# Six places of a six-block Perceiver kernel reordered: first V products, expert split, tail of V, products at norms

**Profile.** One profiled execution on the slowest core, in us unless ns is written; L12 is line 12 of the kernel. 1 busy time (PEld: TensorE's weight loads), 2 busy tenths in 40 slices (PEclk: granted clock), 3 DMA queues, 4 the chain that ended last, 5 costly groups with the idle time before them and its releaser, 6 DMA issues.

```text
span 2636.4 us, 59485 instructions
## 1 busy us (share of the span) xinstructions
PE 2589.4 (98%) x21016; PEld 2189.4 (83%) x21016; DVE 1958.3 (74%) x3862; ACT 1871.4 (71%) x6854; POOL 1276.7 (48%) x2225
## 2 busy tenths in 40 slices
PE   8998999999999999999999999999999998999998
PEld 6876999888888888888888888888888885799997
DVE  8875866578777787777877787777777776655655
ACT  2214444388888888888888888888888886444553
POOL 4433111265566655666556665565655653222222
PEclk9999999999999999999999999999999999999999
DMA  9995443667666666666666666666666653555452
GB/s 387 390 343 213 180 180 144 156 165 177 169 157 168 155 163 167 165 160 157 172 165 162 157 163 166 161 164 165 154 168 164 169 127 120 201 182 188 178 189 72
DMA packets 132443, 473.32 MB, mean 180 GB/s; under 512 B 31144, under 2 KB 31272, under 8 KB 124848
## 3 DMA queue, kind: packets, MB, share of 16 engines
q1 hardware_dynamic: 124896, 456.14, 59.9%
q10 hardware_dynamic: 7248, 13.37, 1.4%
HBM read 244.47 MB, written 17.30 MB: 99 GB/s over the span
## 4 chain that ended last, share of the span: by engine, by line
PE 96%; DVE 1%; DMA 1%; ACT 1%; issue 0%; POOL 0%; SPq 0%; DVEq 0%; POOLq 0%; ACTq 0%
PE PB L644 21%; PE PB L671 15%; PE PB L659 14%; PE PB L679 14%; PE PB L747 7%; PE PB L762 7%; PE PB L455 7%; PE PB L606 6%; PE PB L619 3%; PE PB L496 1%; ACT EE L928 1%; PE PB L553 1%; PE PB L503 1%; DMA WA<-in_l0a 0%; DMA WF<-in_l0f 0%
## 5 line engine op out<-in xcount | busy, mean ns | idle before, releaser
L928 ACT ACTIVATE EE<-PB,small 128x256 f32<-128x256 f32 x3136 | 1442.5, 481 | 205.6 <-DVE small L1299 191.8
L1299 DVE TENSOR_REDUCE small<-PB 128x2 f32<-128x512 f32 x1568 | 1031.8, 683 | 355.5 <-PE PB L671 355.4
L928 ACT ACTIVATION_READ_ACCUMULATOR EE<-PB,small 128x1 f32 x3136 | 663.8, 212 | 0.0
L1563 POOL TENSOR_TENSOR VS<-V,small 128x128 f32<-128x128 f32 x784 | 319.1, 407 | 702.5 <-DVE small L1305 694.5
L644 PE MATMUL PB<-CTX,WKV 128*128 128x256 f32 x4704 | 625.0, 283 | 0.0
L644 PEld LDWEIGHTS PB<-CTX,WKV 128*128 128x128 f32 x4704 | 588.6, 190 | 0.1
L671 PEld LDWEIGHTS PB<-QS,STK 128*128 128x128 f32 x3136 | 469.0, 190 | 125.6 <-issue 82.7
L671 PE MATMUL PB<-QS,STK 128*128 128x256 f32 x3136 | 555.6, 289 | 8.7 <-ACT EE L928 5.8
L659 PE MATMUL PB<-WKV,CTX 128*128 128x512 f32 x1584 | 432.0, 395 | 0.8 <-DVE V L1295 0.8
L679 PE MATMUL PB<-EE,VS 128*32 128x256 f32 x6272 | 379.5, 382 | 1.3 <-POOL VS L1563 1.2
L659 PEld LDWEIGHTS PB<-WKV,CTX 128*128 128x128 f32 x1584 | 273.0, 190 | 36.7 <-DVE V L1295 1.2
(11 more groups left out here) (210 smaller groups left out, 2530.6 us busy)
## 6 DMA issues: line engine op xcount, KB each, us to landing
STK<-KHL SPq DMA_DIRECT2D x1568, 128.0 KB, 2.5
RW<-in_l1f SPq DMA_DIRECT2D x32, 2048.0 KB, 8.0
AR<-in_ctx SPq DMA_DIRECT2D x49, 1024.0 KB, 8.2
RAW<-in_ctx SPq DMA_DIRECT2D x98, 512.0 KB, 3.7
WF<-in_l0f SPq DMA_DIRECT2D x17, 2304.0 KB, 8.6
V<-v_scr SPq DMA_DIRECT2D x64, 256.0 KB, 2.9
v_scr<-RAW ACTq DMA_DIRECT2D x49, 256.0 KB, 7.2
RW<-in_l1a SPq DMA_DIRECT2D x1, 4096.0 KB, 12.7
```

Source lines behind the costliest of these rows:

```text
L928: m = e.activation(EE[:, b, s, :], bank(2 * (k % 2) + half, 256 * (s % 2), 256), ACT.Exp, bias=nm[:, b, s:s + 1], accum_out=su[:, b, s:s + 1])
L1299: e.tensor_reduce(nm[:, k % RING, 2 * half:2 * half + 2], bank(2 * (k % 2) + half).rearrange("p (s i) -> p s i", s=2), axis=AX.X, op=ALU.m ...
L1563: e.tensor_tensor(VS[:, b, :].rearrange("p (s d) -> p s d", s=4), V[:, t % 4, 128 * c:128 * c + 128].rearrange("p (s d) -> p s d", s=4), r ...
```

**Timings so far.**

| | before |
|---|---|
| time, median of 3 runs | 2639.12 us |
| the profiled execution | 2638.13 us |
| its span | 2636.4 us |
| PE busy | 2589.4 us (98%) |
| DVE busy | 1958.3 us (74%) |
| ACT busy | 1871.4 us (71%) |
| chain that ended last: PE | 96% |
| PE's idle time charged to ACT's first split of the context (L455) | 9.8 us, once |
| to ACT's Q copy (L496) | 4.1 us, once |
| to DVE's norms (L430) | 2.7 us, three times |

**Task.**

```python
def _layernorm(x, axis=-1, eps=1e-05): ...        # (x - mean) / sqrt(var + eps), no scale
# x: (1, 256, 512), ctx_1024: (1, 25088, 512), all float32
    def _L0_xattn_ref(x1, x2, W, b):
        part1 = jnp.einsum('bld,ed->ble', x1, W1)
        part2 = jnp.einsum('bld,ed->be', x2, W2) / x2.shape[1]      # the mean of the context, projected
        return part1 + part2[:, None, :] + b
    x = x + _L0_xattn_ref(_layernorm(x), ctx_1024, ...)
    x = x + _L0_attn_ref(_layernorm(x), ...)    # 16 heads, window of 128, causal
    x = x + _L0_ffn_ref(_layernorm(x), ...)     # 16 experts + 1 shared, hidden 384, top 4
    x = x + _L1_xattn_ref(_layernorm(x), ctx_1024, ctx_1024, ...)   # 16 heads, softmax over the 256 queries (axis=1)
...
    x = x + _L1_attn_ref(_layernorm(x), ...)    # rolled by 64, blocks of 128
    x = x + _L1_ffn_ref(_layernorm(x), ...)     # 8 experts of 2048, top 2, then a norm
    return x
```

**Patch.** V's weights are loaded in two halves, and group 2 and group 5 of the context ahead of the pairs they belong to; PE runs 16 products of the identity by itself before the first V product, and ACT splits group 2 in two pieces. `W0` is loaded ahead of the last four pairs of the context (45 to 48), not behind them. The first expert's split (`split0(0, 0)` on ACT) moves from ahead of the first attention to behind its third Q, K copy. The last four late V tiles are projected later, with two parts in some steps. The product by `WO` begins with the two chunks that DVE copies, while ACT copies the others. ACT takes half of the rolled copy. Identity products are issued at three norms. Some bias and V additions of DVE move behind other work.

```diff
+LATE_V = {
+    763: [(128, 0)], 765: [(128, 1)], 767: [(128, 2)], 769: [(129, 0), (129, 1)], 771: [(129, 2)],
+    773: [(130, 0), (130, 1)], 775: [(130, 2)], 777: [(131, 0), (131, 1)], 779: [(131, 2)],
+}
...
+    if k in LATE_V:
+        return LATE_V[k]
     n = (k + 14) // 6
-    return (n, (k + 14) % 6 // 2) if k % 2 and v_tile(n) < NT else None
+    return [(n, (k + 14) % 6 // 2)] if k % 2 and n < 128 else []
...
-            e.dma_start(wraw, a["wkv"][:, 2048:4096]).then_inc(S["d_wkv"], 16)
-            load_sums(1)
+            e.dma_start(wraw[:, 0:1024], a["wkv"][:, 2048:3072]).then_inc(S["d_wv0"], 16)
+            e.dma_start(wraw[:, 1024:2048], a["wkv"][:, 3072:4096]).then_inc(S["d_wv1"], 16)
+            e.dma_start(AR[:, 2048:3072], a["ctx"][2]).then_inc(S["d_first"], 16)
+            e.dma_start(AR[:, 5120:6144], a["ctx"][5]).then_inc(S["d_second"], 16)
+            load_bias(R_XV)
             load_sums(0)
-            load_bias(R_XV)
-            load_sums(2)
+            e.dma_start(AR[:, 3072:4096], a["ctx"][3]).then_inc(S["d_c1"], 16)
+            e.dma_start(AR[:, 4096:5120], a["ctx"][4]).then_inc(S["d_c2"], 16)
+            load_sums(4)
             load_sums(3)
             e.dma_start(X[:, :, :], a["x"]).then_inc(S["d_x"], 16)
             e.dma_start(BC[:, :], a["bcol"]).then_inc(S["d_bc"], 16)
             for n in range(NPAIR):
-                if n + 4 < NPAIR:
+                if n == NPAIR - 8:
+                    e.dma_start(W0[:, :], a["l0x"]).then_inc(S["d_l0x"], 16)
+                if 0 < n < NPAIR - 4:
                     load_sums(n + 4)
                 if n == 6:
-                    w.wait_ge("wv_dve", 3)
-                    w.wait_ge("wv_pool", 1)
-                    e.dma_start(wraw, a["wkv"][:, 0:2048]).then_inc(S["d_wkv"], 16)
-            e.dma_start(W0[:, :], a["l0x"]).then_inc(S["d_l0x"], 16)
...
+            def idle_products(n, b):
+                for _ in range(n):
+                    e.matmul(bank(b, 0, 128), ident[:, :], ident[:, :], start=True, stop=True)
+
+            def turn_x(u, b=0, idle=(0, 0)):
                 w.wait_ge("const", 1)
                 for i in range(2):
+                    idle_products(idle[i], 5)
                     w.wait_ge("ln_xn", 2 * u + i + 1)
                     for c in range(NC):
                         m = e.transpose(bank(b + c // 2, 256 * (c % 2) + 128 * i, 128),
...
 
             def wait_xt(u):
                 if u != 2 and u != 5:
-                    w.wait_ge("xt_dve", (1, 2, 0, 3, 7)[u])
-                if u != 4:
-                    w.wait_ge("xt_act", (1, 2, 4, 5, 0, 7)[u])
+                    w.wait_ge("xt_dve", (1, 2, 0, 3, 5)[u])
+                w.wait_ge("xt_act", (1, 2, 4, 5, 7, 9)[u])
...
             def early_v(r, parts):
                 q, j = r // 2, 128 * (r % 2)
-                w.wait_ge("early_hi", q + 1)
+                if q:
+                    w.wait_ge("early_hi", q + 1)
                 if r >= 3:
                     w.wait_ge("early_out", r - 2)
                 for z in parts:
                     xh, wh = PASSES[z]
-                    if wh:
-                        w.wait_ge("wv_dve", 3)
-                        w.wait_ge("wv_pool", 1)
                     if xh:
                         w.wait_ge("early_lo", q + 1)
                     for c in range(NC):
                         w.wait_ge("wkv_hi", c + 1)
+                        if q == 0:
+                            w.wait_ge("first_hi" if c < 2 else "early_hi", 1)
+                        if wh:
+                            w.wait_ge("wv_lo", c + 1)
                         m = e.matmul(bank(5 + r % 3), CS[:, cs_place(q), xh, c, j:j + 128], WKV[:, 2 + wh, c, :],
                                      start=(z == 0 and c == 0), stop=(z == 2 and c == 3))
                     if z == 2:
                         m.then_inc(S["early_mm"], 1)
 
-            for n in range(NPAIR):
+            w.wait_ge("ident_set", 1)
+            idle_products(16, 7)
+            for parts in (range(2), (2,)):
+                for r in range(2):
+                    early_v(r, parts)
+            for n in range(2, NPAIR):
...
-                turn_x(1 + 3 * u)
+                turn_x(1 + 3 * u, 0, (9 * u, 0))
                 if u == 0:
                     early_v(2 * LAST_Q + 1, (2,))
+                else:
+                    idle_products(2, 5)
...
-            turn_x(2, 6)
+            turn_x(2, 6, (0, 10))
+            idle_products(2, 5)
...
-                elif due_v(k):
-                    project_v(*due_v(k))
+                for n, part in due_v(k):
+                    project_v(n, part)
...
+            w.wait_ge("d_wo", 16)
+            for i in range(2):
+                for c in range(2):
+                    e.matmul(bank(2 + i), OT[:, c, 128 * i:128 * i + 128], WO[:, c, :], start=(c == 0), stop=False)
             w.wait_ge("ot_act", 1)
-            w.wait_ge("d_wo", 16)
-            for i in range(2):
-                for c in range(NC):
+            for i in range(2):
+                for c in range(2, NC):
                     m = e.matmul(bank(2 + i), OT[:, c, 128 * i:128 * i + 128], WO[:, c, :],
-                                 start=(c == 0), stop=(c == NC - 1))
+                                 start=False, stop=(c == NC - 1))
...
-            turn_x(5, 6)
+            turn_x(5, 6, (0, 10))
+            idle_products(2, 5)
...
-            w.wait_ge("d_wkv", 16)
             for c in range(NC):
+                w.wait_ge(f"d_wv{c // 2}", 16)
                 z = slice(512 * c, 512 * c + 512)
                 e.activation(WKV[:, 2, c, :], wraw[:, z], ACT.Copy).then_inc(S["wkv_hi"], 1)
-            for n in range(NPAIR):
+            w.wait_ge("d_first", 16)
+            for p, name in enumerate(("first_hi", "early_hi")):
+                e.activation(CS[:, 0, 0, 2 * p:2 * p + 2].rearrange("p c j -> p (c j)"),
+                             AR[:, 2048 + 512 * p:2560 + 512 * p], ACT.Copy).then_inc(S[name], 1)
...
-                for c, qk in ((0, 0), (0, 1), (1, 0), (1, 1), (2, 0)):
+                for c, qk in ((0, 0), (0, 1), (1, 0)):
                     project_out(c, qk)
+                if u == 0:
+                    w.wait_ge("mean_mm", 1)
+                    split0(0, 0)
+                project_out(1, 1)
+                project_out(2, 0)
...
             move_xt(1)
-            w.wait_ge("mean_mm", 1)
-            split0(0, 0)
             attention(attn[0])
...
+            w.wait_ge("turned", 2 * 4 + 2)
+            d, s, o = XT[:, 2:4, :], bank(1).rearrange("p (c i) -> p c i", c=2), attn[1].roll
+            e.activation(d[:, :, 0:256 - o], s[:, :, o:256], ACT.Copy).then_inc(S["xt_act"], 1)
+            e.activation(d[:, :, 256 - o:256], s[:, :, 0:o], ACT.Copy).then_inc(S["xt_act"], 1)
...
-                    if r // 2 < LAST_Q:
+                    if r // 2 < LAST_Q - 1:
                         early_out(r)
...
+            for r in (2 * LAST_Q - 2, 2 * LAST_Q - 1):
+                early_out(r)
...
-                    for b in range(2):
-                        d, s = XT[:, 2 * b:2 * b + 2, :], bank(b).rearrange("p (c i) -> p c i", c=2)
-                        w.wait_ge("turned", 2 * 4 + b + 1)
-                        e.tensor_copy(d[:, :, 0:n], s[:, :, A.roll:256]).then_inc(S["xt_dve"], 1)
-                        e.tensor_copy(d[:, :, n:256], s[:, :, 0:A.roll]).then_inc(S["xt_dve"], 1)
+                    d, s = XT[:, 0:2, :], bank(0).rearrange("p (c i) -> p c i", c=2)
+                    w.wait_ge("turned", 2 * 4 + 1)
+                    e.tensor_copy(d[:, :, 0:n], s[:, :, A.roll:256]).then_inc(S["xt_dve"], 1)
+                    e.tensor_copy(d[:, :, n:256], s[:, :, 0:A.roll]).then_inc(S["xt_dve"], 1)
                 else:
                     move_xt(1)
                     early_out(2 * LAST_Q + 1)
-                w.wait_ge(f"d_bi{BSLOT[A.ro]}", 16 * (u + 1))
-                for i in range(2):
-                    e.tensor_tensor(X[:, i, :], X[:, i, :], BI[:, BSLOT[A.ro], :], ALU.add).then_inc(S["x_abias"], 1)
...
+                w.wait_ge(f"d_bi{BSLOT[A.ro]}", 16 * (u + 1))
+                for i in range(2):
+                    e.tensor_tensor(X[:, i, :], X[:, i, :], BI[:, BSLOT[A.ro], :], ALU.add).then_inc(S["x_abias"], 1)
...
-            w.wait_ge("mix_mm", NCH)
+            w.wait_ge("mix_mm", NCH - 2)
             e.tensor_copy(OT[:, 0:2, :].rearrange("p c i -> p (c i)"), bank(6)).then_inc(S["ot_dve"], 1)
             w.wait_ge("x_xbias", 2)
             for i in range(2):
                 w.wait_ge("xo_mm", i + 1)
                 e.tensor_tensor(X[:, i, :], X[:, i, :], bank(2 + i), ALU.add).then_inc(S["x_xo"], 1)
                 w.wait_ge("x_xo", i + 1)
-                layernorm(4, i)
+                moments(X, i)
+            for i in range(2):
+                normalised(4, i)
```

(58 more changed lines are left out.)

4 lines of the change are left out of this document (removed).

**Forecast.** PE, 98% busy, was taken to bound nearly all of the kernel. The terms 3 + 5.5 + 2.5 + 1.6 + 3 summed to 15.6 us gained, so 2623.5 us, range 2617 to 2631.

**Outcome.** The edit hardly moved the run time (-0.34%).

The kernel after takes 2628.9 us, the median of 6 runs (2628.62 to 2629.43); beside it on the same chip the kernel before took 2638.97 us (2635.76 to 2639.99). The ratio is 0.9966, with a 95% interval of 0.9956 to 0.9976: 10 us, or about 0.34%, faster.

What follows compares the result with a forecast made beforehand.

Steps and rivals of the forecast that it cites:

- first attention: PE's 4.06 us wait for ACT goes, with 1.9 us of low clock; 6 us, less 0.5 for late expert weights.
- norms: Waits stay but the clock may hold, in the rolled attention and before the experts; 3 us of a possible 4.4.
- end of the fourth block: Four late V parts move there from full stretches, 2.5 us; the product by WO starts 0.8 us sooner.
- rolled copy: After the product by WO, sharing the rolled copy saves 0.8 us.
- the beginning: V stage: first V product 1.8 us sooner, raised clock up to 3.0 us more; 4.8 us, counted as 3.
- W0's 2 MB ahead of the last pairs: End of V stage: W0's load, about 5 us at 388 GB/s, goes ahead of context pairs; the mean may come late.

**Why the prediction was right in its range and wrong in three of its terms.**

The main cause of the 10 us: the split of the first expert's weights no longer stands on ACT ahead of the Q, K copies, and identity products at three norms hold PE's clock (1.00 from 245 to 255 us, where it was 0.55 and 0.76 with the split alone), so that this gain is not given back. With these two parts alone the kernel went from 2636.28 to 2629.22 us, a ratio of 0.9967 (0.9954 to 0.998), while the whole change has 0.9966 (0.9956 to 0.9976). The other parts about cancel: with the old beginning put back in the whole change the kernel took 2626.65 us, 10.3 under its runs of before, and the new beginning gives most of that surplus up again. The forecast was 2623.5 us, in a range of 2617 to 2631; 2628.9 was measured, inside the range but 5.4 us above its centre. Of the 15.6 us forecast as gain, 10 came. In the two profiles, 8.8 us apart, the terms are: first attention 7.2, norms 2.7, end of the fourth block 1.6, rolled copy 0.2, the rest of the fourth block 0.6 (not forecast), and the beginning a loss of 3.6 where 3 were forecast as gain. That the time fell in the range is owed in part to its width: the beginning alone missed by 6.6 us.

**The first attention, forecast at 5.5 us: right, 7.1 measured.** The step was that PE's wait of 4.06 us for ACT goes, and with it 1.9 us of low clock on the 8 products behind it. In the kernel before, ACT stood 5.95 us for the expert's weights to land, with the Q, K copies behind it. The low clock reached further than 8 products: it was 0.65 and 0.67 in the two windows from 205 to 215 us, and the 16 small products of the scores after them took 1.67 us, not 0.94; it is 1.00 in both windows now. From the first Q, K product to the first experts the way took 53.7 us before, 46.5 after, and 46.6 with the move of the split as the only change. At the start, behind 9.8 us of idleness, products were about half as fast as later (0.43 us apart, not 0.23); around the 4.06 us stop the clock was 0.65.

**The norms, forecast at 3 us of a possible 4.4: right, and worth more than that once the split has moved.** The 4.4 us counted all three norms. In the kernel before the clock was 1.00 behind the one ahead of the first experts, so only two had something to give, 1.7 us in the rolled attention (24 products in 5.42 us, not 7.13) and 1.0 in the last experts. With the split moved and nothing else, the same 2.69 us wait ahead of the first experts left the clock at 0.55, and their first 72 products took 11.38 us, not 9.06; in the whole change without the identity products at the norms it was 0.50. That is why the 7.1 us of the split appeared as 1.3 us in the time: in the profile 0.6 us were lost ahead of the stage, 2.3 at the first experts and 2.3 in the fourth block. Of these last 2.3 us, 1.3 stand ahead of the block's last 108 us and 1.0 in them, where the clock read 0.50 from 2195 to 2200 us against 1.00 before; around 500 us it read 0.51 and 1.00 in two windows against 0.84 and 0.82. That the clock took them is argued from these windows, not shown by a run. Without identity products at the norms the kernel takes 2634.66 us, 5.8 us more than with them; the profiles place 4.9 us of that at the norms. Added to the split alone they also bring 5.8 us (1.3 us under its own runs of before without them, 7.1 with them).

**The beginning, forecast at 3 us gained: wrong, 3.6 us lost.** The step that failed is the one from "the first V product comes 1.8 us sooner, warm" to a stage that is 4.8 us shorter. PE did begin 1.6 us sooner, with the clock up (V products 0.23 us apart, not 0.43: that identity products raise the clock beforehand held), and at 15 us it had started 30 V products instead of 12, which is 4.1 us of work. It then ran out of free banks at 16.7 us and waited 3.6 us for DVE's additions, went on at a granted clock of 0.50 from 20 to 25 us, and was 8 products behind the old kernel at 30 us, 12 behind at 80 us and 3.6 us behind at the product by W0 (185.96 us against 182.37). With the old beginning put back, that product came at 182.58 and the kernel took 2626.65 us, 2.5 less than a kernel that ran beside it with the new beginning (2629.16). What the prediction had not followed is the order of the loads past the first group. Pair 0 was loaded later, so DVE's first sum began at 12.97 us and not at 11.26; pair 4, whose place that sum frees, was asked for at 15.3 us and not at 13.6; and the load of pair 3, which needs no sum, now stood behind it in SyncE's program. DMA moved nothing from 15 to 16 us, and 1.1 MB less by 30 us (9.83 against 10.93), about 2.8 us at the 393 GB/s of the stage, whose DMA share stays at 1.02 up to 180 us. Putting two of DVE's additions ahead of its second sum removed the wait at 16.7 and the low clock, and PE was level with the old kernel at 30 us; but DMA had still moved 9.88 MB, PE was 12 products behind at 80 us again, the product by W0 came only 0.9 us sooner and the time stayed (2629.72). So the larger part of the loss follows the missing loads. That pair 3's place in the order causes it is read from the traces; no run moves that load alone.

**W0's 2 MB ahead of the last pairs, the risk for which 1.8 us were taken off: no effect with the new beginning.** With W0 loaded behind them again, the last high part comes 3.3 us sooner (177.80 us, not 181.12), but PE's first product by W0 starts at 185.88 us instead of 185.96, and the kernel takes 2629.16 us. The mechanism was there, and PE did not stand behind it.

**The end of the fourth block, forecast at 2.5 us for the late V tiles and 0.8 for WO: mis-sized, 1.6 together.** From one product of K to the product by WO, with the same work between them, it is 107.9 and 108.0 us in two kernels with the old order and 106.3 us in four with the new one. Two more kernels, one of either order, took 1.0 us longer where the clock was at 0.50 for about 7 us of this stretch (109.0 us, with 0.95, 0.50 and 0.86 in the windows from 2190 to 2205 us; 107.3 us, with 0.70 and 0.61 in those from 2190 to 2200). The block as a whole hides this gain, as its first part differs by up to 3.9 us between kernels with the same order. **The rolled copy, forecast at 0.8 us: 0.2.** From the product by WO to the rolled Q, K products it is 12.20 us with the old copies and 12.02 with the new ones. From the start of the second half's turn to those products 0.5 us are saved (1.95 and 1.45), but that turn starts 0.3 us later behind the product by WO.

**What to carry to other kernels.**

Where a wait leaves PE idle, price the clock behind it too (here 1.9 us on the 8 products behind the 4.06 us), and ask where the next waits of the same length stand: here a gain of 7.1 us in one stage was 1.3 in the time when the clock fell at later waits, and cheap identity products in those waits made it stay (10 of them in 2.40 us ahead of the first experts). Starting the bound engine sooner was worth only what its suppliers could follow (V 1.6 us sooner, the product by W0 3.6 us later); walk the order of loads, sums and bank releases forward until the old schedule is met again. Look above all for a load that has to wait and stands ahead of one that could start: here DMA stood still behind it (0 GB/s from 15 to 16 us). After moving work, compare the starts of each stage in both traces rather than the end alone: here the beginning, the first attention and the rest moved by +3.6, -7.2 and -5.2 us. And compare a short stretch with the same work in it, where the whole stage varies from one execution to the next: 1.6 us showed over 108 us that 1726 us had hidden.

**What the runs showed of the hardware.**

The same wait left the clock up in one kernel and down in two. PE stood 2.68 us at the norm ahead of the first experts in the kernel before, with a granted clock of 1.00 up to 255 us, and 2.69 us in two other kernels, with 0.55 and 0.50 behind it. What differed was the time of the wait and the work ahead of it; which of them decides was not settled. Executions of the same instructions differ as well: behind the same wait of 3.6 us in the V stage the clock from 20 to 25 us read 0.50 in two kernels and 0.66 in a third that is equal up to there. So one profile does not tell which of several short waits will lower the clock.

With identity products at the norms the mean clock hardly varied from run to run. The mean granted clock of an execution was 0.997 to 0.999 in all 32 runs of the five kernels that have them, and 0.993 to 0.997 in 56 runs of three kernels that do not. The times vary less too, though not in every kernel: over 0.8 to 4.2 us with them (5 to 8 runs each), over 3.6 to 7.6 us without (10 to 25 runs each).

The granted clock does not show a slow beginning, because it is not recorded yet. From 10 to 15 us the window reads 1.00 in the kernel before, where PE made 12 products, and in the kernel after, where it made 24 of the same shape. The first record begins at 15.3 us in the one and at 5.2 in the other (13.0 with the old beginning put back), and up to that moment products start 0.43 us apart (identity products 0.21), behind it 0.23 (0.11). The count of starts tells it, the busy time (5.00 us in both) does not: each product's record is longer than the distance to the next, 0.64 us in the mean of these 12 against 0.43. No run here shows where a product really ended.
